# A graph convolution over 256 slots: the bias of every second slot by a TensorE matmul, x by a plain transfer

**Profiler page.** One profiled execution on the slowest core, in us unless ns is written; L12 is line 12 of the kernel. 1 busy time (PEld: TensorE's weight loads), 2 busy tenths in 40 slices (PEclk: granted clock), 3 DMA queues, 4 the chain that ended last, 5 costly groups with the idle time before them and its releaser, 6 DMA issues.

```text
span 2050.5 us, 23800 instructions
## 1 busy us (share of the span) xinstructions
PE 1922.5 (94%) x8132; PEld 1530.5 (75%) x8132; DVE 1680.9 (82%) x2418; ACT 929.9 (45%) x1111; POOL 1566.8 (76%) x1316
## 2 busy tenths in 40 slices
PE   0949989999999999999999999999999999999997
PEld 0427767787877877877777877777778788888886
DVE  7796999999979998899979999799988787643333
ACT  0315444545454444544445544544445454444432
POOL 0106877878888788887888888887888888888886
PEclk9969999999999999999999999999999999999999
DMA  9848989799998999899998999899997889989997
GB/s 361 313 139 236 308 266 266 195 313 292 330 256 238 322 301 312 213 283 299 322 285 205 320 295 317 238 247 319 306 274 192 222 212 241 235 217 233 233 231 175
DMA packets 150071, 541.33 MB, mean 264 GB/s; under 512 B 17088, under 2 KB 17600, under 8 KB 149952
## 3 DMA queue, kind: packets, MB, share of 16 engines
q1 hardware_dynamic: 113088, 405.59, 56.7%
q0 software_dynamic: 36864, 134.23, 34.5%
HBM read 405.54 MB, written 134.22 MB: 263 GB/s over the span
## 4 chain that ended last, share of the span: by engine, by line
PE 58%; DVE 36%; issue 3%; DMA 2%; ACT 0%; POOL 0%; POOLq 0%; SPq 0%; DVEq 0%; ACTq 0%
PE ps_y L326 14%; PE ps_y L327 14%; PE ps_y L328 14%; DVE low L600 5%; DVE o_sb L660 5%; DVE xs L551 5%; DVE rest L609 5%; DVE y_lo L654 4%; PE ps_out L351 4%; PE ps_out L353 4%; PE ps_out L352 4%; DVE work L579 3%; DVE adj_lo L617 2%; DMA stage<-x_time_dram 2%; DVE prob L613 2%
## 5 line engine op out<-in xcount | busy, mean ns | idle before, releaser
L513 POOL TENSOR_TENSOR o_sb<-o_sb,x_nat 128x512 f32<-128x512 f32 x512 | 666.0, 1335 | 311.7 <-DVE o_sb L660 236.7
L326 PE MATMUL ps_y<-adj_hi,xt_hi 128*128 128x512 f32 x2048 | 816.5, 399 | 34.2 <-DVE adj_lo L617 34.2
L327 PE MATMUL ps_y<-adj_lo,xt_hi 128*128 128x512 f32 x2048 | 800.9, 391 | 0.0
L328 PE MATMUL ps_y<-adj_hi,xt_lo 128*128 128x512 f32 x2048 | 800.2, 391 | 0.0
L503 POOL TENSOR_TENSOR xt_lo<-xt_in,xt_hi 128x512 fp32r<-128x512 f32 x512 | 677.9, 1359 | 68.3 <-ACT xt_hi L457 68.3
L660 DVE TENSOR_TENSOR o_sb<-ps_out,emb_sb 128x1024 f32<-128x1024 f32 x256 | 311.9, 1218 | 319.9 <-PE ps_out L353 319.9
L469 ACT CAST y_hi<-ps_y 128x1024 fp32r<-128x1024 f32 x256 | 259.4, 1013 | 535.9 <-PE ps_y L328 535.8
L326 PEld LDWEIGHTS ps_y<-adj_hi,xt_hi 128*128 128x128 f32 x2048 | 386.9, 189 | 125.2 <-DVE adj_lo L617 37.5
L327 PEld LDWEIGHTS ps_y<-adj_lo,xt_hi 128*128 128x128 f32 x2048 | 386.9, 189 | 87.7 <-issue 8.1
L328 PEld LDWEIGHTS ps_y<-adj_hi,xt_lo 128*128 128x128 f32 x2048 | 386.7, 189 | 81.8
L463 ACT COPY x_nat<-bias_e 128x1024 f32<-128x1024 f32 x256 | 269.4, 1052 | 115.9 <-POOL o_sb L513 70.4
(11 more groups left out here) (77 smaller groups left out, 1075.8 us busy)
## 6 DMA issues: line engine op xcount, KB each, us to landing
xt_in<-xt_dram SPq DMA_DIRECT2D x256, 512.0 KB, 4.6
x_nat<-x_dram POOLq DMA_DIRECT2D x256, 512.0 KB, 8.0
out_dram<-o_sb SPq DMA_DIRECT2D x256, 512.0 KB, 4.9
stage<-x_time_dram SPq DMA_DIRECT2D x224, 512.0 KB, 8.4
stage<-x_dram SPq DMA_DIRECT2D x32, 512.0 KB, 4.5
cw_sb<-cw_dram SPq DMA_DIRECT2D x1, 1024.0 KB, 7.7
cwa_sb<-cwa_dram SPq DMA_DIRECT2D x1, 1024.0 KB, 9.9
memT_sb<-mem_t_dram SPq DMA_DIRECT2D x1, 256.0 KB, 5.6
```

The lines of the kernel that those rows point to most:

```text
L326: nc.tensor.matmul(o, xt_hi[:, g % XS, s, i, :], hi, start=i == 0, stop=False)
L327: nc.tensor.matmul(o, xt_hi[:, g % XS, s, i, :], lo, start=False, stop=False)
L328: last = nc.tensor.matmul(o, xt_lo[:, g % XS, s, i, :], hi, start=False, stop=i == NT - 1)
L513: nc.gpsimd.tensor_tensor(o_sb[:, g % OB, s, :], o_sb[:, g % OB, s, :], x_nat[:, g % XN, s, :], ALU.add).then_inc(row_done, 1)
```

**Starting point.**

- median of 3 runs: 2063.03 us (2055.47 to 2064.38)
- the profiled execution: 2052.33 us, its span 2050.5 us
- PE busy: 1922.5 us, 94%
- DVE busy: 1680.9 us, 82%
- POOL busy: 1566.8 us, 76%
- ACT busy: 929.9 us, 45%
- chain that ended last: PE 58%, DVE 36%, issue 3%, DMA 2%

**Task.**

```python
B, C, N, T = 8, 128, 512, 64
xw = einsum('bcnt,dc->bdnt', x, W_w) + W_b[None, :, None, None]
h = transpose(xw, (0, 3, 2, 1)).sum(axis=1)
...                                   # two attention maps, a logit, softmax -> adj_w
mask = zeros_like(adj_w).at[bi, ni, top_k(adj_w, int(n * 0.8))[1]].set(1.0)
adj = adj_w * mask
xh = einsum('bcnt,bnm->bcmt', xw, adj)
xh = einsum('bcnt,cd->bdnt', xh, theta)
out = einsum('bcnt,dc->bdnt', xh, conv_w) + conv_b[None, :, None, None]
return out * emb + x
```

**Change tried.** With g the step (a pair of slots), even steps no longer copy the bias into `x_nat`: x arrives by a plain transfer that SyncE starts, a seventh matmul of 96 rows into each slot's `ps_out` adds the W_b part, and `scale_out` adds conv_b while it scales. Odd steps keep the accumulating transfer. The bias now goes through the column sums of adj: TensorE sums them with 8 matmuls instead of the 12 of before, ScalarE and VectorE put them in `column_sums` as a high and a low part, and one more matmul makes the bias row. `make_bias` comes one step later in VectorE's order.

```diff
+def on_pe(g):
+    return g % 2 == 0
...
+            def load_x(g):                       # SyncE
+                if g < STEPS and on_pe(g):
+                    if g >= XN:
+                        sp.wait_ge(row_done, 2 * (g - XN + 1))
+                    sp.dma_start(x_nat[:, g % XN, :, :], x_flat[g]).then_inc(x_landed[g % XN], 16)
...
                 if g >= 3:
                     store(g - 3)
+                load_x(g)
...
-            def sum_bias(b):
+            def sum_columns(b):
...
                 for i in range(NT):
-                    hi, lo = adj_hi[:, b % 2, i, :], adj_lo[:, b % 2, i, :]
-                    nc.tensor.matmul(ps_adj[:, 1, :], pb_split[:, 0, :], hi, start=i == 0, stop=False)
-                    nc.tensor.matmul(ps_adj[:, 1, :], pb_split[:, 0, :], lo, start=False, stop=False)
-                    last = nc.tensor.matmul(ps_adj[:, 1, :], pb_split[:, 1, :], hi, start=False, stop=i == NT - 1)
-                last.then_inc(bias_done, 1)
+                    nc.tensor.matmul(ps_adj[:, 1, :], parts[:, :], adj_hi[:, b % 2, i, :], start=i == 0, stop=False)
+                    last = nc.tensor.matmul(ps_adj[:, 1, :], parts[:, :], adj_lo[:, b % 2, i, :], start=False, stop=i == NT - 1)
+                last.then_inc(sums_done_ps, 1)
+
+            def add_bias(o, b, start):
+                return nc.tensor.matmul(o, pb_rows[0:96, :], column_sums[0:96, b % 2, :], start=start, stop=True)
+
+            def sum_bias(b):
+                pe.wait_ge(sums_ready, b + 1)
+                add_bias(ps_adj[:, 1, :], b, True).then_inc(bias_done, 1)
...
-                    last = nc.tensor.matmul(o, p_split[:, 0, :], y_lo[:, g % YB, s, :], start=False, stop=True)
+                    last = nc.tensor.matmul(o, p_split[:, 0, :], y_lo[:, g % YB, s, :], start=False, stop=not on_pe(g))
+                    if on_pe(g):
+                        last = add_bias(o, g // PAIRS, False)
                 last.then_inc(mix_done, 1)
...
                     if u == 0:
+                        sum_columns(b)
+                    if u == 2:
                         sum_bias(b)
...
+            def take_sums(b):                    # ScalarE, at u == 2
+                act.wait_ge(sums_done_ps, b + 1)
+                nc.scalar.copy(column_sums[:, b % 2, :], ps_adj[:, 1, :]).then_inc(sums_high, 1)
...
             def set_bias(g):
+                if on_pe(g):
+                    return
...
             def load_x(g):                       # GpSimd
-                pool.wait_ge(xb_set, g + 1)
+                if on_pe(g):
+                    return
+                pool.wait_ge(xb_set, biased(g))
                 nc.gpsimd.dma_start(x_nat[:, g % XN, :, :], x_flat[g], accum_op=ALU.add).then_inc(xb_landed[g % XN], 16)
...
+            def low_sums(b):                     # VectorE, at u == 2
+                dve.wait_ge(sums_high, b + 1)
+                V.tensor_tensor(column_sums[32:64, b % 2, :], ps_adj[32:64, 1, :], column_sums[32:64, b % 2, :], ALU.subtract).then_inc(sums_ready, 1)
...
-                V.tensor_tensor(o_sb[:, g % OB, :, :], ps_out[:, :, :], emb_sb[:, None, :].to_broadcast([P, 2, N]), ALU.mult).then_inc(scaled_ready, 1)
+                if on_pe(g):
+                    V.scalar_tensor_tensor(o_sb[:, g % OB, :, :], ps_out[:, :, :], cb_sb[:, 0:1], emb_sb[:, None, :].to_broadcast([P, 2, N]), ALU.add, ALU.mult).then_inc(scaled_ready, 1)
+                else:
+                    V.tensor_tensor(o_sb[:, g % OB, :, :], ps_out[:, :, :], emb_sb[:, None, :].to_broadcast([P, 2, N]), ALU.mult).then_inc(scaled_ready, 1)
...
+                if g < STEPS and u == 4:
+                    make_bias(b)
...
                 if g < STEPS and u == 2:
-                    make_bias(b)
+                    low_sums(b)
```

More of the change, by code:

```diff
@@ L48, with uses, biased @@
 PROJECT_WH_0 = 50
+def on_pe(g):
+    return g % 2 == 0
+def uses(g, kind):
+    return sum(on_pe(k) == kind for k in range(g % XN, g + 1, XN))
+def biased(g):
+    return sum(not on_pe(k) for k in range(g + 1))
 def making(b, u, offset):
@@ L120, in build @@
         p_split = sb("p_split", [P, 2, P], F32R)
-        pb_split = sb("pb_split", [P, 2, P], F32R)
+        pb_rows = sb("pb_rows", [P, P], F32R)
+        parts = sb("parts", [P, P], F32R)
+        column_sums = sb("column_sums", [P, 2, N], F32R)
         bias_e = sb("bias_e", [P, 2, N])
@@ L145, in build @@
         xt_landed = [sem(f"xt_landed{i}") for i in range(XT)]
+        x_landed = [sem(f"x_landed{i}") for i in range(XN)]
+        sums_done_ps = sem("sums_done_ps")
+        sums_high = sem("sums_high")
+        sums_ready = sem("sums_ready")
         xb_set = sem("xb_set")
@@ L203, in _ @@
             o_flat = out.rearrange("b q c k n -> (b q) c k n")
+            x_flat = x.rearrange("b q c k n -> (b q) c k n")
             def load_chunk(c):
@@ L384, in _ @@
             act.wait_ge(pre_sb, 4)
-            nc.scalar.copy(pb_split[:, 0, :], pb_row[:, :]).then_inc(pre_sb, 1)
+            nc.scalar.copy(pb_rows[:, :], pb_row[:, :]).then_inc(pre_sb, 1)
             act.wait_ge(pre_sb, 7)
@@ L480, in _ @@
                     split_y(g - 1)
+                    if u == 2:
+                        take_sums(b)
                     set_bias(g - 1)
@@ L505, in load_x @@
             def load_x(g):
-                pool.wait_ge(xb_set, g + 1)
+                if on_pe(g):
+                    return
+                pool.wait_ge(xb_set, biased(g))
                 nc.gpsimd.dma_start(x_nat[:, g % XN, :, :], x_flat[g], accum_op=ALU.add).then_inc(xb_landed[g % XN], 16)
             def add_skip(g):
-                pool.wait_ge(xb_landed[g % XN], 16 * (g // XN + 1))
+                if on_pe(g):
+                    pool.wait_ge(x_landed[g % XN], 16 * uses(g, True))
+                else:
+                    pool.wait_ge(xb_landed[g % XN], 16 * uses(g, False))
                 pool.wait_ge(scaled_ready, g + 1)
@@ L621, in make_bias @@
                 if b >= 2:
-                    dve.wait_ge(xb_set, PAIRS * (b - 1))
+                    dve.wait_ge(xb_set, biased(PAIRS * (b - 1) - 1))
                 V.scalar_tensor_tensor(bias_e[:, b % 2, :], ps_adj[:, 1, :], cb_sb[:, 0:1], emb_sb[:, :], ALU.add, ALU.mult).then_inc(bias_ready, 1)
+            def low_sums(b):
+                dve.wait_ge(sums_high, b + 1)
+                V.tensor_tensor(column_sums[32:64, b % 2, :], ps_adj[32:64, 1, :], column_sums[32:64, b % 2, :], ALU.subtract).then_inc(sums_ready, 1)
             def side(b, u):
@@ L665, in _ @@
             V.tensor_tensor(p_split[:, 1, :], pT[:, :], p_split[:, 0, :], ALU.subtract).then_inc(pre_sb, 1)
-            V.tensor_tensor(pb_split[:, 1, :], pb_row[:, :], pb_split[:, 0, :], ALU.subtract).then_inc(pre_sb, 1)
+            V.tensor_tensor(pb_rows[64:96, :], pb_row[64:96, :], pb_rows[64:96, :], ALU.subtract)
+            V.tensor_scalar(parts[:, :], pb_row[:, :], 0.0, 1.0 / 32, ALU.mult, ALU.add).then_inc(pre_sb, 1)
             for u in range(PROJECT_H, UNITS):
```

**Predicted.** The prediction took TensorE to bound the steps: 2063 us before, plus 53 us for 232 more matmuls, minus 18 us of waits given back, made 2098 us, with a range of 2080 to 2113 us (slower by over 0.5%: 86%).

**Outcome.** Change in run time: +1.5%.

The changed kernel takes 2091.08 us (median of 4 runs, 2089.48 to 2092.52) where the kernel before takes 2062.14 us (4 runs): a ratio of 1.0149, with a 95% interval of 1.0134 to 1.0165. The profiled execution took 2092.52 us, with a span of 2090.7 us. It is slower, by 29 us.

The account below looks back on a forecast made before the run.

Parts of the forecast that it names:

- TensorE bounds the steps: Whole step loop: TensorE sets the time, busy 390 of 400 us in 400 to 800 us, 200 of 200 later.
- 53 us of matmuls, 0.227 us each: TensorE's own order: 256 matmuls more in the slots, bias sums' savings taken off, 232 net, all lengthening the path.
- The 5 us that the prediction took off: Bias sums: 3 of 12 matmuls fewer in each of 8, already netted in the 232 matmuls or 53 us.
- the longer chain through the column sums: New way to the bias: may cost a wait of a microsecond or two per sample; no term in the sum.
- Waits given back, 15 to 20 us: TensorE's waits for VectorE: steps 0.2 us longer on average let VectorE catch up sooner, returning a third of them.
- a third of an estimated 50 us: TensorE's waits: 30 to 40 us in 400 to 1650 us, estimated 50 in the whole run; a third comes back.
- The strongest way to the other side: Lighter DMA traffic and freer GpSimd end VectorE's bursts; all 50 us of waits go, time stays 2063 us; within 0.5%: 9%.
- 53 - 18 = 35: Whole run: 53 us of added matmuls less 18 us of waits given back, on top of 2063 us.

**Why the prediction was right.**

The main cause of the measured outcome: TensorE, whose matmuls follow each other without gaps through most of the run, got 256 more of them, and nothing that the change takes away had bounded it. With the extra matmuls alone (a seventh per slot in even steps, transfers as before) the kernel took 2093.38 us against 2059.43, ratio 1.0156; with everything of the change except those matmuls it took 2059.85 us, ratio 1.0000 (0.9990 to 1.0009). The whole change has 1.0149.

- **TensorE bounds the steps: right.** The prediction read 390 of 400 us busy, and 200 of 200 in a later stretch. Removing 135 us of ScalarE's copies, 105 us of GpSimd's work and half of the accumulating transfers (DMA share 0.98 to 0.90 in 400 to 800 us) moved the time by nothing: TensorE's waits of any size between 400 and 1650 us ended with VectorE (the scaled output, the low adjacency).
- **53 us of matmuls, 0.227 us each: right in kind.** The 256 matmuls came to 58.0 us in the loop of the trace. The 5 us that the prediction took off for 24 fewer matmuls in the bias sums were not seen: with the new way to the bias alone the ratio was 1.0004 (0.9989 to 1.0018). Whether the longer chain through the column sums, for which it allowed a microsecond or two per sample, took them up stays open.
- **Waits given back, 15 to 20 us, because VectorE catches up in longer steps: right in mechanism, a little small.** Comparing the changed kernel with the one that lacks only the bias matmuls, stalls (what the starts of two matmuls lie apart beyond 0.227 us) fell by 21.7 us. VectorE's burst, its work without a gap where one sample follows another, lasted 20.9 us in both (21.0 before), and TensorE arrived 1.0 us later at the wait that ends with it. The extra matmul alone shortened the waits too (the scaled output 17.5 to 12.8 us, the low adjacency 10.7 to 5.9 us in 400 to 1650 us), with the transfers unchanged. The larger part came back at the scaled output (21.0 to 9.0 us in 400 to 1650 us against the kernel without the bias matmuls; the low adjacency 11.0 to 5.5); how, only the totals show there. The sum behind the 15 to 20 us was lucky: it took a third of an estimated 50 us, where the trace of before has 90.4 us of stalls, and under a quarter came back.
- **Missed: the clock, 8.2 us back in this pair.** Without the bias matmuls TensorE ran some 3 us at half of its clock behind five of its six waits of 2.2 to 2.4 us (from start to start) for the low adjacency, matmuls 0.43 us apart in place of 0.227, that is at 1.2 of 2.4 GHz. In the changed kernel that wait is 1.2 us, at the first turn 1.9, and from 400 us on no 20 us window has a granted clock below 1.00; without the bias matmuls five have, before three. The kernel before had six such waits of 2.1 to 2.3 us without a fall, so what decides stays open, and against its trace only 5.0 us came back (9.4 to 4.4). The Trainium skill, page "TensorE: Matmul & The Clock Gate", section "What's actually happening", says that how busy TensorE has been recently sets its clock; that the falls came behind waits agrees.
- **Missed: 96 rows, 5.6 us lost.** From the first of a step's two 96-row matmuls on, seven distances from start to start were 0.234 us in place of 0.227 where the trace was read. On 128 rows, the last 32 zero, they were 0.227 us, as with an extra matmul of 128 rows; that kernel took 2087.69 us in place of 2091.08, a difference at the edge of the noise. The Trainium skill, page "TensorE: Matmul & The Clock Gate", section "Why this matters for your kernels", says that a single matmul of 32 rows takes as long as one of 128; no run here has 32 rows, and in this stream 96 rows took a little longer.
- **The strongest way to the other side did not happen.** It had the lighter DMA traffic and the freer GpSimd take VectorE's bursts away. That alone changed nothing: with the lighter traffic and without the bias matmuls the stalls were 97.4 us in the trace, 90.4 in that of before, and the burst at a sample's turn took 20.9 us, 21.0 before.

In sum, 58.0 us added, 21.7 of stalls and 8.2 of half clock given back, 5.6 lost to the 96 rows: 33.7 us in the traces of that pair, 29 us by the medians of before and after, where the prediction had 53 - 18 = 35. That these lie so close is partly luck: the 8.2 us of clock, which it did not have, are set off by the 5.6 us lost to the 96 rows and by the 5 us that it took off and no run shows.

**What to carry to other kernels.**

Work moved from idle engines and queues onto the engine that bounds the kernel costs about what its instructions cost there; relief elsewhere counts only where a wait of the bounding engine ends with it. The price is not the full sum, though: where another engine comes late in bursts, added work fills waits, here 22 of 58 us, and in the pair of traces 8 us more of half clock went with them. To measure such a price, run the added instructions alone on the old kernel, and the new kernel without them.

**What was not expected of the hardware.**

A 96-row fp32r matmul among 128-row ones lengthens not its own distance alone but that of the matmuls after it (0.234 us for 0.227 over seven distances from the first of two); padding it with 32 zero rows removed this. And a wait of about 2.2 us in an otherwise gapless stream of matmuls was followed by some 3 us at half clock (granted 0.66 in a 5 us window) five times out of six in one kernel, and never in another with six waits of 2.1 to 2.3 us; behind waits of 1.2 us the clock stayed at 1.00. No run here shows what decides.
